# A graph layer's edge gather: an eighth tile moved from column copies to GpSimd in all but two pairs

## What was changed

`COL_EVERY` says how many pairs lie between two pairs that take their eighth tile by columns. It goes from 2 to 196, so only pair 11 and the last pair, 207, keep columns; in the 97 pairs 13, 15, ..., 205 GpSimd gathers all eight tiles, and the second product of the eighth tile (L921) is gone.

```diff
 EARLY = 16
 COL_FROM = 11
-COL_EVERY = 2
+COL_EVERY = LAST_PAIR - 11
 COL_TILE = PT - 1
```

## The program it belongs to

```python
msg_in = concatenate([nodes[row], nodes[col], edge_features], axis=-1)   # row = src, col = dst
messages = relu(msg_in @ mW1 + mb1) @ mW2 + mb2
aggregated = segment_sum(messages, col, num_segments=12500)
upd_in = concatenate([nodes, aggregated], axis=-1)
out = layernorm(x + relu(upd_in @ uW1 + ub1) @ uW2 + ub2)
```

## The kernel as it stood

| | before |
|---|---|
| median of 3 runs | 2583.27 us |
| profiled execution | 2564.03 us |
| its span | 2562.3 us |
| mean granted TensorE clock | 0.693 |
| busy: TensorE matmul | 1608.0 us (63%) |
| busy: GpSimd | 1479.8 us (58%) |
| busy: VectorE | 1132.0 us (44%) |
| busy: ScalarE | 967.3 us (38%) |
| DMA, mean over the span | 91 GB/s |

### Its profile

The page is one execution under the profiler, slowest core; times in us unless marked ns, Lnnn a source line. Parts: engine busy times, 40 slices in busy tenths (PEclk is TensorE's granted clock), DMA queues, the critical chain, the costliest instruction groups (busy, mean ns, idle before and its releaser), DMA issues.

```text
span 2562.3 us, 35123 instructions
## 1 busy us (share of the span) xinstructions
PE 1608.0 (63%) x8744; PEld 1452.5 (57%) x8744; DVE 1132.0 (44%) x4860; ACT 967.3 (38%) x6697; POOL 1479.8 (58%) x1576
## 2 busy tenths in 40 slices
PE   6575565655756557567566656565557665667656
PEld 5475555544745546556456546465556654566655
DVE  5244434534543345445435435444335434535342
ACT  3033334433533343343433433444334343434332
POOL 5635666565566655655664655556665666565652
PEclk8676667777766667667767667677566767767675
DMA  8333334333433333434334333333333333334330
GB/s 216 95 94 86 96 80 98 90 80 93 103 87 84 92 77 91 98 78 108 80 80 106 79 77 94 92 93 95 78 81 94 94 78 96 89 82 107 78 90 22
DMA packets 102735, 232.73 MB, mean 91 GB/s; under 512 B 47018, under 2 KB 63223, under 8 KB 89917
## 3 DMA queue, kind: packets, MB, share of 16 engines
q1 hardware_dynamic: 42532, 124.03, 19.3%
q0 software_dynamic: 49952, 100.83, 16.5%
q10 hardware_dynamic: 10046, 5.59, 1.0%
HBM read 220.66 MB, written 9.60 MB: 90 GB/s over the span
## 4 chain that ended last, share of the span: by engine, by line
another core or an unknown queue 26%; issue 21%; DVE 18%; PE 10%; POOL 8%; DMA 6%; DVEq 4%; ACT 4%; SPq 1%; ACTq 1%
POOL gath L799 8%; DVE col_x L539 6%; DMA gath<-table_src,idx_all 6%; DVE hid L1300 5%; PE ps_pre L914 4%; DVEq L500 4%; DVE onehot L1263 3%; ACT col_x L516 3%; PE ps_sum L934 3%; DVE lhs L1271 1%; DVE xz L1327 1%; PE ps_sum L847 1%; DVE agg L1326 1%; ACTq L500 1%
## 5 line engine op out<-in xcount | busy, mean ns | idle before, releaser
L799 POOL DMA_INDIRECT gath<-table_src,idx_all x1513 | 1431.2, 946 | 1002.9 <-issue 452.6
L934 PE MATMUL ps_sum<-onehot,hid 128*128 128x96 f32 x3322 | 593.6, 344 | 484.4 <-ACT rhs L1067 254.5
L934 PEld LDWEIGHTS ps_sum<-onehot,hid 128*128 128x128 f32 x3322 | 551.8, 254 | 529.7 <-issue 448.1
L914 PE MATMUL ps_pre<-rhs,lhs 128*128 128x128 f32 x3226 | 609.8, 365 | 354.2 <-DVE lhs L1271 286.9
L914 PEld LDWEIGHTS ps_pre<-rhs,lhs 128*128 128x128 f32 x3226 | 572.5, 274 | 379.2 <-DVE lhs L1271 306.6
L516 ACT COPY col_x<-xz 64x1 f32 x5960 | 637.2, 188 | 392.6 <-issue 386.0
L1271 DVE TENSOR_SCALAR_CACHE_REDUCE lhs<-lhs,place 96x1024 f32<-96x1024 int32 x208 | 264.1, 1270 | 1027.3 <-remote 831.3
L539 DVE TENSOR_TENSOR col_x<-xz 64x2 int32 x3366 | 276.5, 148 | 180.4 <-issue 177.5
L1105 ACT ACTIVATE hid<-hid 128x1024 f32<-128x1024 f32 x202 | 212.1, 1050 | 238.3 <-DVE hid L1300 132.0
L1300 DVE TENSOR_TENSOR hid<-ps_pre,gath 128x1024 f32<-128x1024 f32 x202 | 246.7, 1221 | 98.0 <-DMA gath<-table_src,idx_all 43.8
L1067 ACT COPY rhs<-ps_sum 96x128 f32<-96x128 f32 x208 | 53.7, 259 | 431.0 <-DVE xz L1327 212.9
(11 more groups left out here) (136 smaller groups left out, 702.4 us busy)
## 6 DMA issues: line engine op xcount, KB each, us to landing
lhs<-in_dst_dram SPq DMA_DIRECT2D x99, 768.0 KB
lhs<-in_edgeT_dram SPq DMA_DIRECT2D x98, 256.0 KB
gath<-table_src,idx_all POOLq DMA_INDIRECT x1513
table_src<-gath SPq DMA_DIRECT2D x12, 512.0 KB
xwin<-in_xT_dram SPq DMA_DIRECT2D x208, 24.0 KB
lhs<-in_dst_dram SPq DMA_DIRECT2D x10, 384.0 KB
out_dram<-late_b ACTq DMA_DIRECT2D x48, 64.0 KB, 2.1
xz<-in_xT_dram ACTq DMA_DIRECT2D x4, 512.0 KB, 10.9
```

What stands on the lines that cost most here:

```text
L799: pool.indirect_dma_start(gath[0:m, k, j * H:(j + 1) * H], None, table_src, src_by_tile(p, j, m)).then_inc(gathered[k], 16)
L914: mm = nc.tensor.matmul(to[0:m, j * H:(j + 1) * H], lhs[:, k, j * P:j * P + m], rhs[:, k, :], start=True, stop=not by_cols)
L934: nc.tensor.matmul(bank[:, 0:WIN], hid[0:m, k, j * H:(j + 1) * H], hot(k, j, m), start=(j == 0), stop=(m == TAIL or j == PT - 1))
```

## Forecast, written ahead of the run

The prediction took GpSimd's round of gathers and landing as the bound: 11.51 + 1.2 = 12.71 us per pair, against 11.99, adds 140 us over 194 pairs to 2583.27, about 2720 us, range 2530 to 2810.

## Timing with the edit

Change in run time: +7.5%.

The kernel after takes 2777.51 us (median of 10 runs, 2731.06 to 2810.07), the kernel before 2573.05 us (10 runs): ratio 1.0751, with a 95% interval of 1.0657 to 1.0846. Ratios are taken over each kernel's faster runs, those within about 1.5% of its fastest, so they can differ a little from the quotient of the medians. The profiled execution of the kernel after took 2815.78 us, somewhat longer than the median, so its pair times lie some 0.2 us above those of a median run ((2815.78 - 2777.51) / 194).

A forecast was written before the change was run, and what follows sets the result against it.

The forecast's parts named there:

- The addition waited only 31.7 us for gathers, so the vector, scalar and tensor engines set much of the pace before.: Kernel before, 300 to 2400 us: these engines, ScalarE's 60 column copies with 352.0 us of gaps included, set much of 11.99 us per pair.
- the sum: Whole kernel: 11.51 + 1.2 = 12.71 us per pair, 0.72 x 194 = 140 us on top of 2583.27, about 2720 us.
- GpSimd's round becomes the pace.: Without nearly all column copies, the compute chain runs ahead and waits for each gather; GpSimd's round sets the time per pair.
- Eight gathers with an undisturbed landing take 11.51 us.: GpSimd's round, read from 1295.51 to 1307.02: 11.51 us against 11.99 us per pair, alone 93 us off over 194 pairs.
- The load is released 6 to 8 us after a landing, into the last gathers.: Transfer for two pairs: compute following each landing at fixed distance releases it 6 to 8 us later, every second pair.
- 2.4 us of the 4.0 us on average per two pairs.: Landing wait: of 4.0 us over the undisturbed 1.82 us, 2.4 us were expected on average, 1.2 us per pair.
- The strongest way to the other side, loads that fall early in the rounds, for about 2490 us.: Transfers fall early in GpSimd's rounds, landings stay near 1.8 us, about 2490 us; chance of faster 0.20.

## Looking back

### Why the prediction was right, and 58 us too low

The main cause: without columns the computation keeps step with the landings of the gathers, and this puts the 1 MB load for two pairs onto the last gathers of every second round, whose landing then takes 5.5 us instead of 1.8 us. Per pair GpSimd's wait for the landing grew from 2.19 to 3.62 us, by 1.4 us, and the pair from 11.99 to 13.33 us. Measured, the change took the kernel from 2573.05 to 2777.51 us, ratio 1.0751 (1.0657 to 1.0846). With the same load held back until a landing, so that most of it is issued early in a round, and nothing else changed, the kernel took 0.9956 of the time before (0.9917 to 0.9994); with the load made small it took 2494.59 us beside 2517.09 us, and there the addition no longer waited for gathers (5.4 us in all), so the long landings themselves seem to keep up the step that causes them.

- *The addition waited only 31.7 us for gathers, so the vector, scalar and tensor engines set much of the pace before.* This doesn't follow, though the sum doesn't rest on it, since it takes GpSimd's time per pair on both sides. GpSimd waited only 81.8 of 2100 us for a free buffer in the kernel before, so its own loop was nearly the pace already. With the load made small it was the pace outright, and the addition waited 5.4 us in all; VectorE waited at its comparison (L1271), 1226.6 us there and 721.3 us in the kernel before (300 to 2400 us), for an event that the profile doesn't name. How much of the pace before the column copies set isn't shown.
- *GpSimd's round becomes the pace.* Right. GpSimd's gathers and their landing are 73% of the chain that ended last (44% and 29%), and "issue", most of it the gaps between the gathers, another 19%; VectorE's addition waits 1595.1 us for gathers where it waited 31.7 us. The busy shares would have led elsewhere: GpSimd went from 58% to 56%.
- *Eight gathers with an undisturbed landing take 11.51 us.* Right, and to be seen in every other round of the kernel after: 11.53 us from 1264.26 to 1275.79. With the load moved a pair takes 11.74 us.
- *The load is released 6 to 8 us after a landing, into the last gathers.* Right, and a little late: 8.8 us after the addition begins (1222.31 to 1231.10) and, two pairs on, 7.6 us (1249.31 to 1256.86). TensorE's sixteen products on this way take 3.53 us after 3.98 us of idle time at 1225.64, and 3.78 us after 9.67 us at 1241.20; the granted clock from 1241 to 1245 us is 0.50 of full speed, the lower of its two levels (1.2 GHz). In the kernel before the same products took 2.05 us at 1246.09, at a granted clock of 1.00 (2.4 GHz).
- *2.4 us of the 4.0 us on average per two pairs.* This is the term that was mis-sized. The estimate allowed for loads that miss the last gathers; hardly any did (76 of 78 loads fell into the last 7 us before the last gather was out). The landing took more than 2.5 us in 76 of 157 rounds from 300 to 2400 us, nearly every second one, and in these 5.51 us, 3.7 us over the undisturbed 1.82 us. Per pair that is 1.8 us and not 1.2 us, and the pair takes 13.33 us and not 12.71 us in the profiled execution. 0.62 us over 194 pairs are 120 us. From these come off 38 us by which the profiled execution exceeds the median, 10 us by which the kernel before came out under the 2583.27 us of the sum, and 9 us by which its profiled execution lies under its median. That leaves 63 us, near the 58 us by which the median lies above the forecast; pair times read from one stretch come no closer.
- *The strongest way to the other side, loads that fall early in the rounds, for about 2490 us.* The mechanism exists: with most loads put there by a wait the loss is gone. It doesn't come about by itself, since in the kernel after TensorE's release of the buffers follows each landing at nearly the same distance (75 of 78 loads 7 to 9.5 us after the start of a round). The size was too hopeful: 0.4% less than before and not 3.6% (2490 of 2583.27).

The eighth gather isn't the main cause, though it is the work that was added: with the columns taken away and seven gathers left in the odd pairs, the kernel already took 1.0556 of the time before (1.0486 to 1.0626), and with the eighth gather it is 1.0751. With the eighth gather added and the columns kept it took 1.0552 (1.0494 to 1.0609), for another reason: there the computation doesn't wait for the landings (3.0 us in all), and GpSimd, whose loop was nearly the pace before, gets 12.47 us per pair. The two halves together cost less than their sum. In the whole change the added gather (0.47 us per pair) is about paid for by the waits for free buffers that end (0.47 us); with the columns kept they go on (0.43 us per pair), and where they come from wasn't settled.

The Trainium skill, page "DMA: Bandwidth & Descriptors", section "Queues, rings and completion order", says that each DMA engine serves the queues that have work for it in turn, a packet at a time. The traces agree as far as they go: the gathers are on a queue of their own, and in the kernel after each of the 76 landings of more than 2.5 us came within 9 us after the issue of a load on another one (5.51 us in the mean, 1.84 us for the rest). They don't show how the packets of the two took turns.

### What to carry to other kernels

A queue that issues, waits for its own landing and issues again was the pace of this kernel at a busy share of 56%: read the wait for the landing with the issue, and ask how long the queue waited for anybody else. That an engine hardly waits at the instruction that consumes the data doesn't show that this engine sets the pace; it may wait at another instruction. Before work is taken off a chain that runs beside it, ask what this chain's irregular pace kept apart; once it waits for the other one, what it releases can fall at the same place of each round, as here, and a large transfer that falls on the transfer that somebody waits for delays it every time. One wait that moves the large transfer to an early place can be worth more than the work that was moved: 1.0751 became 0.9956. The same wait in the kernel before hardly moved the load and gained nothing clear (0.9945, 0.9875 to 1.0015): see in the trace where the transfer ends up.

### What the runs showed of the hardware

- A 1 MB load made the landing of a round's gathers 3.7 us longer when it was issued around the last one (5.51 us against 1.84 us in the kernel after). With the load held back until a landing, 57 loads that issued their larger part at least 7 us before the last gather was out left the landing at 1.79 us, and 24 that did so 2 to 7 us before made it 3.52 us.
- The kernel before, unchanged, had medians of 2573.05, 2517.09 and 2608.43 us at three different times, 3.6% apart; the runs of each time lay within 2.1%.
